# Inverse norms of k by logarithm, exponential and a Newton step, in a kernel of five engines with a written order

## The chip, the cores and the metric

The kernel runs on the 8 cores of one Trainium2 chip. Every core does the same program on its own two of the sixteen sequences, and no core talks to another. The metric is the device time of the slowest core in microseconds. Each core has five engines with instruction queues of their own, which run in order: TensorE (PE; its weight loads are shown as PEld), VectorE (DVE), ScalarE (ACT), GpSimd (POOL) and SyncE (SP, which here only issues DMAs).

## What is computed

A sequence of 256 tokens of 128 numbers goes through a "decoder" branch and through two layers with local attention and a gated feed-forward part; both branches meet at the end. Cut to what matters here:

```python
# decoder branch: masked softmax attention without projections of k and v, then tanh
out = tanh(concat([x, softmax(mask(x @ w_dec @ x.T)) @ x]) @ w_out.T + b_out)
# two layers, 8 heads of 64, windows of 64 tokens that see themselves and the window before
def l2norm(t):
    return t / clip(norm(t, axis=-1), 1e-12)
def layer(x):
    q, k, v = split(shift_token(x) @ wqkv, 3)
    q, k = l2norm(q) * q_scale, l2norm(k) * k_scale
    q, k = rotary_xpos(q, k)
    x = x + local_attention(q, k, v) @ wo
    h = layernorm(shift_token(x)) * g + b
    a, g = split(h @ w1 + b1, 2)
    return x + (a * gelu(g)) @ w2 + b2
```

The change concerns the factor 1 / norm(k), one number for each token and head.

## The kernel before

A core has two sequences of two tiles of 128 tokens, four tiles in each of two layers: tiles 0 to 3 are layer 0, tiles 4 to 7 layer 1 (tile n + 4 needs what tile n left). Each tile goes through about forty steps, and each step is a small function of one engine: its waits on semaphores, a few instructions, and the semaphore that it raises. The steps of k in a tile are:

- TensorE, `k_project`: k of the tile, 128 tokens x 512 (8 heads of 64), into a bank of PSUM. In layer 1 the product is made of three passes with split weights (`round_weights` on ScalarE and `split_weights` on GpSimd make them).
- ScalarE, `k_square`; VectorE, `k_sums` (sum of squares of each head) and `k_clip` (their clipped form, `k_ssq_c`, 128 x 8).
- GpSimd, `k_inverse` (lines 448 to 452): the inverse root of these 128 x 8 numbers as one power with exponent -0.5, into `k_rnorm`.
- VectorE, `k_rope` (two products with rotation tables); GpSimd, `k_sum` (L476, adds them) and `k_norm` (L482, multiplies by `k_rnorm`).
- TensorE, `k_transpose` (L988), ScalarE, `k_copy` (L571), then `scores` on TensorE.

q goes the same way (`q_inverse`, `q_sum`, `q_norm`, `q_transpose`, `q_copy`). After the scores come `max_even`/`max_odd` on VectorE, `exps_even`/`exps_odd` on ScalarE (L580, eight exponentials of 128 x 128 in a tile), `p_transpose`, `p_copy` (L589), `apply_values`, `norm_values`, `o_transpose`, `o_copy`, `output`, `x_add`, and the feed-forward part: `shift`, `ffn_stats`, `inverse_std` (GpSimd, two small dependent instructions, L436 and L438), `ffn_norm`, `norm_transpose`, `norm_copy`, `up` (three blocks), `gelu` (L616, three), `hidden`, `down`, `ffn_add`. `add_b2` on GpSimd (L491) prepares the residual. The decoder branch has steps of its own beside tiles 0 to 3, and `tanh` (L652) once for each sequence.

What sets the order is a table, `ORDER`: for each step a list with one number for each tile. Each engine sorts its own steps by these numbers and issues them in that order, so the table is the whole schedule. `keep_busy` (L904) are matmuls of zeros whose result nobody reads; they fill TensorE's queue early in the program.

ScalarE's functions need tables. In the kernel before, the build places a load of the right table ahead of an activation whose function is not in the current one; `exp_table` (L622) is an exponential of one number that does no work of its own and makes the build place such a load at a chosen point.

Of the kernel before, what the change touches and what calls it, by code (L numbers as in the profile page):

```python
# [35 lines left out]
QK_SCALE = 8.0  # L36
EARLY_VALUES = 2
# [13 lines left out]
        "keep_busy": [1, 2, 3, 4, 5, 6, 7, 8, 9, 11, 12, 13, 16, 17, 18, 19, 22, 23, 25, 28, 29, 30, 31, 34, 35, 37,  # L51
        38, 39, 40, 41, 42, 44, 45, 46, 48, 49, 56, 57, 62, 63, 71, 72, 78, 79, 81, 83, 84, 119, 120, 121],
        "x_transpose": [24, 47, 91, 101, 253, 308, 366, 419],
        "k_project": [32, 64, 103, 155, 260, 323, 379, 438],
        "q_project": [51, 85, 111, 138, 264, 319, 382, 427],
        "dec_tokens": [66, 144],
        "dec_query": [74, 127],
        "v_project": [59, 97, 132, 229, 304, 364, 395, 462],
# [2 lines left out]
        "q_transpose": [108, 141, 182, 233, 316, 368, 431, 470],
        "dec_context": [124, 185],
        "k_transpose": [117, 160, 198, 256, 325, 384, 445, 479],
        "scores": [129, 171, 207, 278, 336, 404, 451, 486],
        "p_transpose_even": [148, 193, 226, 309, 370, 434, 467, 510],
        "p_transpose_odd": [151, 201, 227, 312, 374, 442, 472, 517],
        "apply_values": [165, 211, 269, 332, 393, 457, 484, 525],
        "output": [189, 240, 290, 352, 423, 475, 499, 542],
        "shift": [196, 249, 300, 360, 430, 502, 513, 549],
        "norm_transpose": [209, 266, 318, 378, 455, 516, 532, 563],  # L70
        "up": [216, 221, 237, 274, 284, 287, 328, 330, 347, 387, 389, 402, 481, 483, 495, 523, 528, 538, 540, 546,
        551, 569, 571, 573],
        "down": [245, 295, 356, 412, 505, 553, 558, 581],
        "keep_busy_late": [576, 577, 580, 583],
        "exp_table": [415],
        "round_weights": [167, 238, 248],
# [1198 lines left out]
```

## Time and profile before

| | us |
|---|---|
| median of 3 runs (lowest, highest) | 120.03 (119.6, 132.97) |
| the profiled execution | 119.87 |
| its span on the slowest core, core 0 | 117.9 |
| spans of the eight cores | 116.4 to 117.9 |

The profile shows one execution. Its rows give, for each engine, instructions with a start and a duration; all times count from the start of the span. An engine is "idle" before an instruction when nothing of its own runs, and the row names what it was released by. Ends of matmuls are modelled, and matmuls overlap each other, so the chain of waits gives the pace of a row of matmuls better than their durations do.

### The profile page before, as it was taken

How to read it: one execution, taken by the hardware profiler on the slowest of the kernel's cores; microseconds unless marked ns; L12 is line 12 of the kernel's file. 1: busy time of each engine (PE TensorE's matmuls, PEld its weight loads, DVE VectorE, ACT ScalarE, POOL GpSimd, SP SyncE). 2: the span in 40 equal slices, each digit the busy share in tenths (PEclk: the TensorE clock that was granted, in tenths of full speed). 3: DMA queues.
4: the chain of work that ended last, by engine and by line, in shares of the span. 5: the costliest groups of instructions: out<-in, count | busy, mean ns of one | idle time of the engine just before them, and what ended most of it. 6: DMA issues, size and time to landing. Idle time of an engine off the chain costs nothing.

```text
span 117.9 us, 3193 instructions; the slowest of 8 cores (116.4 to 117.9 us)
## 1 busy us (share of the span) xinstructions
PE 107.5 (91%) x1121; PEld 85.3 (72%) x1122; DVE 79.8 (68%) x221; ACT 87.5 (74%) x217; POOL 78.9 (67%) x87
## 2 busy tenths in 40 slices
PE   6996999999997999999899999999699999989880
PEld 4562665867795878689788888778588977878650
DVE  1449688894887674599739955895992084564762
ACT  4044499679888599847999899899939979983440
POOL 0508999989998999879857993996899201601200
PEclk9999999999999999999999999999999999999999
DMA  4699985230000000300000004000000022000010
GB/s 66 149 274 315 321 276 175 67 83 0 8 0 0 6 0 4 86 6 3 0 0 6 3 0 90 8 0 0 0 6 0 0 47 49 0 28 0 3 45 22
DMA packets 3887, 6.32 MB, mean 54 GB/s; under 512 B 558, under 2 KB 1966, under 8 KB 3872
## 3 DMA queue, kind: packets, MB, share of 16 engines
q1 hardware_dynamic: 3872, 6.12, 18.8%
q8 instruction: 9, 0.15, 0.5%
q14 instruction: 6, 0.05, 0.2%
HBM read 4.79 MB, written 0.26 MB: 43 GB/s over the span
## 4 chain that ended last, share of the span: by engine, by line
PE 59%; ACT 9%; POOL 8%; DVE 7%; DMA 6%; issue 6%; SPq 2%; DVEq 0%; ACTq 0%; POOLq 0%
PE psum L934 7%; PE psum L1125 6%; DMA wqkv_sb<-in_wqkv 6%; PE psum L1056 4%; PE psum L1035 4%; PE psum L1134 3%; PE psum L1073 3%; ACT prob L580 3%; PE psum L939 3%; PE psum L1064 3%; PE psum L988 2%; PE psum L980 2%; PE psum L1057 2%; PE psum L1021 2%; PE psum L943 2%
## 5 line engine op out<-in xcount | busy, mean ns | idle before, releaser
L580 ACT ACTIVATE prob<-psum,nmax 128x128 f32<-128x128 f32 x64 | 17.5, 386 | 1.7 <-DVE nmax L775 1.5
L451 POOL TENSOR_TENSOR k_rnorm<-k_ssq_c,minus_half 128x8 f32<-128x8 f32 x8 | 13.1, 1644 | 6.7 <-DVE k_ssq_c L736 6.7
L1125 PE MATMUL psum<-hnT,w_sb 128*114 128x128 f32 (+1 forms) x96 | 13.8, 280 | 0.7 <-ACT hnT L604 0.7
L934 PE MATMUL psum<-wqkv_sb,hT 128*128 128x512 f32 x24 | 12.3, 605 | 1.0 <-DMA wqkv_sb<-in_wqkv 0.9
L457 POOL TENSOR_TENSOR q_rnorm<-q_ssq_c,minus_half 128x8 f32<-128x8 f32 x8 | 13.2, 1646 | 0.1
L1125 PEld LDWEIGHTS psum<-hnT,w_sb 128*114 128x114 f32 (+1 forms) x96 | 11.5, 178 | 2.0 <-ACT hnT L604 1.2
L436 POOL TENSOR_SCALAR var_eps<-mean_var 128x1 f32<-128x1 f32 x12 | 2.7, 222 | 14.9 <-DVE mean_var L696 14.9
L616 ACT ACTIVATE gl<-psum,b_sb 114x128 f32<-114x128 f32 (+1 forms) x24 | 8.5, 367 | 4.5 <-PE psum L1125 4.2
L463 POOL TENSOR_TENSOR qa<-qa,qb 128x512 f32<-128x512 f32 x8 | 10.2, 1271 | 2.1 <-DVE qb L759 2.1
L775 DVE TENSOR_REDUCE nmax<-psum 128x4 f32<-128x512 f32 x16 | 10.4, 681 | 1.0 <-PE psum L1026 0.9
L825 DVE SCALAR_TENSOR_TENSOR hidT<-psum,b_sb,gl 114x128 f32<-114x128 f32 (+1 forms) x24 | 7.8, 345 | 3.8 <-ACT gl L616 3.2
L476 POOL TENSOR_TENSOR ka<-ka,kb 128x512 f32<-128x512 f32 x8 | 10.2, 1277 | 0.0
L904 PE MATMUL psum<-warm 128*128 128x256 bf16 x50 | 8.8, 324 | 1.2 <-DVE warm L673 1.2
L1073 PE MATMUL psum<-wo_sb,oT 128*128 128x128 f32 x64 | 9.0, 283 | 0.8 <-ACT oT L596 0.8
L589 ACT ACTIVATE pT<-psum 128x512 f32<-128x512 f32 x16 | 9.7, 626 | 0.0
L1035 PE MATMUL psum<-ident,prob 128*128 128x128 f32 x64 | 9.2, 275 | 0.3 <-ACT prob L580 0.3
L1057 PE MATMUL psum<-v_sb,pT 128*64 128x65 f32 x128 | 9.2, 225 | 0.0
L904 PEld LDWEIGHTS psum<-warm 128*128 128x128 bf16 x50 | 5.7, 117 | 4.5 <-issue 1.7
L1073 PEld LDWEIGHTS psum<-wo_sb,oT 128*128 128x128 f32 x64 | 7.8, 191 | 1.5 <-ACT oT L596 1.4
L482 POOL TENSOR_TENSOR ka<-ka,k_rnorm 128x512 f32<-128x512 f32 x8 | 8.5, 1057 | 0.5
L469 POOL TENSOR_TENSOR qa<-qa,q_rnorm 128x512 f32<-128x512 f32 x8 | 8.3, 1043 | 0.5
L1026 PE MATMUL psum<-kT,qT 64*64 64x128 f32 x128 | 8.3, 269 | 0.0
(130 smaller groups left out, 302.8 us busy)
## 6 DMA issues: line engine op xcount, KB each, us to landing
wqkv_sb<-in_wqkv SPq DMA_DIRECT2D x6, 256.0 KB, 10.6
v_mid<-v_sb SPq DMA_DIRECT2D x8, 130.0 KB, 2.3
w_sb<-in_w SPq DMA_DIRECT2D x1, 682.0 KB
wo_sb<-in_wo SPq DMA_DIRECT2D x1, 512.0 KB, 10.3
late_sb<-in_late SPq DMA_DIRECT2D x1, 450.5 KB, 10.0
decode_sb<-in_decode SPq DMA_DIRECT2D x1, 448.0 KB, 7.9
rotate_sb<-in_rotate SPq DMA_DIRECT2D x2, 192.0 KB, 5.5
w_sb<-in_w SPq DMA_DIRECT2D x1, 342.0 KB
```

Of the source, the lines that this page charges most:

```text
L451: pool.tensor_tensor(k_rnorm[:, n % NT, :], k_ssq_c[:, n % 2], minus_half[:], ALU.pow).then_inc(k_rnorm_ready, 1)
L457: pool.tensor_tensor(q_rnorm[:, n % NT, :], q_ssq_c[:, n % 2], minus_half[:], ALU.pow).then_inc(q_rnorm_ready, 1)
L463: pool.tensor_tensor(qa[:, n % 2], qa[:, n % 2], qb[:, n % 2], ALU.add).then_inc(q_summed, 1)
L476: pool.tensor_tensor(ka[:, n % 2], ka[:, n % 2], kb[:, n % 2], ALU.add).then_inc(k_summed, 1)
L580: ins = act.activation(prob[:, n % 2, e, j * P:(j + 1) * P], S[e][:, j * P:(j + 1) * P], ACT.Exp, bias=nmax[:, n % 2, e, j:j + 1])
L775: dve.tensor_reduce(nmax[:, n % 2, e, :], S[e].rearrange("p (j k) -> p j k", j=4), AXX, ALU.max, negate=True).then_inc(nmax_ready, 1)
L904: pe.matmul(S_EVEN[:, 0:2 * P], warm[:, 0:P], warm[:, 0:2 * P], start=True, stop=True)
L934: pe.matmul(bank, hT[:, s, t * P:(t + 1) * P], wqkv_sb[:, 0, i], start=True, stop=True).then_inc(done, 1)
L1035: ins = pe.transpose(S[e][:, c * P:(c + 1) * P], prob[:, n % 2, e, c * P:(c + 1) * P], ident[:])
L1057: ins = pe.matmul(o[WIN:P], w[:, WIN:P], v_sb[:, u, h, :], start=True, stop=True)
L1073: ins = pe.matmul(O[:, 0:D], oT[:, n % 2, c, :], wo_sb[:, l, c, :], start=c == 0, stop=c == NCH - 1)
L1125: ins = pe.matmul(bank[0:H, cols], w1_sb[:, l, f], hnT[:, n % 2], start=True, stop=True)
```

## The change

`k_inverse` no longer takes a power. ScalarE makes a first guess of the inverse root, exp(-0.5 ln(s)), with two activations on 128 x 8 numbers (`k_ln`, `k_invert`), and GpSimd improves it with one Newton step, y (1.5 - 0.5 s y y), in four instructions, each of which waits for the one before. `q_inverse` stays a power. Tables are now loaded by hand with `with_tables`, ahead of the waits of the step that needs them; the set with both logarithm and exponential takes the place of the one for exponentials, and the step `exp_table` is gone. `ORDER` is new for nearly all steps of all engines; 2 of its lines are shown.

```diff
+EXP_SET = "natural_log_exp_and_others"
+GELU_SET = "gelu_and_others"
...
-        "split_weights": [197, 242, 262],
...
-        "k_inverse": [54, 140, 176, 225, 273, 349, 392, 454],
...
+        "split_weights": [251, 259, 273],
...
+        "k_inverse": [56, 142, 177, 230, 317, 374, 441, 484],
...
+            def newton_step(n, square, guess, dst, step):
+
+
+                y, (a, b, c) = guess[:, n % 2], [newton[:, j] for j in range(3)]
+                pool.tensor_tensor(a, square[:, n % 2], y, ALU.mult).then_inc(step, 1)
+                pool.wait_ge(step, 3 * n + 1)
+                pool.tensor_tensor(b, a, y, ALU.mult).then_inc(step, 1)
+                pool.wait_ge(step, 3 * n + 2)
+                pool.tensor_scalar(c, b, -0.5, 1.5, ALU.mult, ALU.add).then_inc(step, 1)
+                pool.wait_ge(step, 3 * n + 3)
+                return pool.tensor_tensor(dst[:, n % NT, :], c, y, ALU.mult)
+
             def k_inverse(n):
 
-                pool.wait_ge(k_ssq_ready, n + 1)
-                pool.tensor_tensor(k_rnorm[:, n % NT, :], k_ssq_c[:, n % 2], minus_half[:],
-                                   ALU.pow).then_inc(k_rnorm_ready, 1)
+                pool.wait_ge(k_guessed, n + 1)
+                newton_step(n, k_ssq_c, k_guess, k_rnorm, k_step).then_inc(k_rnorm_ready, 1)
...
+            def with_tables(name):
+
+                if loaded[-1:] != [name]:
+                    act.preload_act_table_set(name)
+                    loaded.append(name)
+
+            with_tables(EXP_SET)
...
+            def k_ln(n):
+
+                with_tables(EXP_SET)
+                act.wait_ge(k_ssq_ready, n + 1)
+                act.activation(k_log[:, n % 2], k_ssq_c[:, n % 2], ACT.Ln).then_inc(k_logged, 1)
+
+            def k_invert(n):
+
+                with_tables(EXP_SET)
+                act.wait_ge(k_logged, n + 1)
+                if n >= 2:
+                    act.wait_ge(k_rnorm_ready, n - 1)
+                act.activation(k_guess[:, n % 2], k_log[:, n % 2], ACT.Exp, scale=-0.5).then_inc(k_guessed, 1)
...
             def exps(n, e):
 
+                with_tables(EXP_SET)
...
             def gelu(n, j):
 
+                with_tables(GELU_SET)
...
-            def exp_table(_):
-
-                act.wait_ge(filled, 1)
-                act.activation(act_set[:, 1:2], act_set[:, 0:1], ACT.Exp)
-
```

The steps `tanh`, `silu_tanh` and `dec_exps` call `with_tables` in the same way. Three places of the new order are shown. On GpSimd at the end of layer 0, from the inverse of q of tile 3 on, before:

```order
L457 TENSOR_TENSOR q_rnorm<-q_ssq_c,minus_half 128x8
L463 TENSOR_TENSOR qa<-qa,qb 128x512
L469 TENSOR_TENSOR qa<-qa,q_rnorm 128x512
L451 TENSOR_TENSOR k_rnorm<-k_ssq_c,minus_half 128x8
L491 TENSOR_TENSOR x_res<-x_att,late_sb 128x128
L476 TENSOR_TENSOR ka<-ka,kb 128x512
L445 TENSOR_TENSOR wqkv_lo<-wqkv_sb,wqkv_hi 128x512
L482 TENSOR_TENSOR ka<-ka,k_rnorm 128x512
L436 TENSOR_SCALAR var_eps<-mean_var 128x1
```

The same place now, from the second GpSimd instruction of that tile's q (newton holds the values between the four small instructions, k_guess comes from ScalarE):

```order
L482 TENSOR_TENSOR qa<-qa,qb 128x512
L488 TENSOR_TENSOR qa<-qa,q_rnorm 128x512
L460 TENSOR_TENSOR newton<-k_ssq_c,k_guess 128x8
L462 TENSOR_TENSOR newton<-newton,k_guess 128x8
L464 TENSOR_SCALAR newton<-newton 128x8
L466 TENSOR_TENSOR k_rnorm<-newton,k_guess 128x8
L510 TENSOR_TENSOR x_res<-x_att,late_sb 128x128
L495 TENSOR_TENSOR ka<-ka,kb 128x512
L501 TENSOR_TENSOR ka<-ka,k_rnorm 128x512
L453 TENSOR_TENSOR wqkv_lo<-wqkv_sb,wqkv_hi 128x512 x2
L444 TENSOR_SCALAR var_eps<-mean_var 128x1
```

The split_weights (wqkv_lo) that stood ahead of k_norm of tile 3 stands behind it now, together with the second one.

On ScalarE in layer 1, from the last gelu of tile 3 to the exponentials of tile 5 (prob), before:

```order
L616 ACTIVATE gl<-psum,b_sb 113x128
L556 ACTIVATE v_sb<-psum 128x8x64
L622 ACT_TABLE_LOAD
L622 ACTIVATE act<-act 1x1
L596 ACTIVATE oT<-psum 128x512
L531 ACTIVATE hT_hi<-psum 64x128
L532 ACTIVATE hT_hi<-psum 64x128
L580 ACTIVATE prob<-psum,nmax 128x128 x8
```

The same place now (k_log and k_guess are those of tile 6):

```order
L640 ACTIVATE oT<-psum 128x512
L661 ACTIVATE gl<-psum,b_sb 113x128
L599 ACTIVATE v_sb<-psum 128x8x64
L525 ACT_TABLE_LOAD
L583 ACTIVATE k_log<-k_ssq_c 128x8
L591 ACTIVATE k_guess<-k_log 128x8
L560 ACTIVATE hT_hi<-psum 64x128
L561 ACTIVATE hT_hi<-psum 64x128
L624 ACTIVATE prob<-psum,nmax 128x128 x8
```

o_copy of tile 4 (oT) moved ahead of the last gelu, and the pair of tile 6 stands where the exponential of one number stood.

On ScalarE near the end, from o_copy of tile 6 to the first gelu of tile 5, before (s_all is the second tanh, pT the two p_copy of tile 7, hnT the norm_copy of tile 5):

```order
L596 ACTIVATE oT<-psum 128x512
L652 ACTIVATE s_all<-s_all 128x256
L616 ACTIVATE gl<-psum,b_sb 113x128
L580 ACT_TABLE_LOAD
L580 ACTIVATE prob<-psum,nmax 128x128 x8
L589 ACTIVATE pT<-psum 128x512
L604 ACTIVATE hnT<-psum,late_sb 128x128
L589 ACTIVATE pT<-psum 128x512
L657 ACTIVATE gate<-x_res 128x128
L616 ACT_TABLE_LOAD
```

The same place now:

```order
L640 ACTIVATE oT<-psum 128x512
L661 ACTIVATE gl<-psum,b_sb 113x128
L525 ACT_TABLE_LOAD
L624 ACTIVATE prob<-psum,nmax 128x128 x8
L633 ACTIVATE pT<-psum 128x512 x2
L648 ACTIVATE hnT<-psum,late_sb 128x128
L525 ACT_TABLE_LOAD
```

The tanh left this place for one behind the gelu of tile 5, and both p_copy of tile 7 stand ahead of norm_copy.

## Rows read from the trace of the kernel before

**Rows 1.** The page: span, and section 1, busy time of each engine
```profile
span 117.9 us, 3193 instructions; the slowest of 8 cores (116.4 to 117.9 us)
...
PE 107.5 (91%) x1121; PEld 85.3 (72%) x1122; DVE 79.8 (68%) x221; ACT 87.5 (74%) x217; POOL 78.9 (67%) x87
```

**Rows 2.** Busy time by stretch; columns are start and end, length, engines
```profile
11.00:36.00 25.00, 24.97 (x224) 17.97 (x225) 19.26 (x50) 19.41 (x57) 23.75 (x22) 1.00 0.38 120
36.00:48.00 12.00, 10.98 (x133) 9.11 (x133) 7.96 (x21) 10.11 (x26) 10.92 (x12) 1.00 0.07 17
48.00:93.00 45.00, 42.81 (x505) 36.31 (x504) 33.23 (x82) 38.48 (x92) 37.02 (x37) 1.00 0.04 10
93.00:118.00 25.00, 19.96 (x222) 16.64 (x221) 13.96 (x45) 15.41 (x37) 3.56 (x9) 1.00 0.09 23
```

**Rows 3.** Waits of PE, 11 to 114 us, the three longest: total, times, longest
```profile
PE psum L1009 <- ACT kT L571: 1.1, 1, 1.1
PE psum L934 <- DMA wqkv_sb<-in_wqkv: 0.9, 1, 0.9
PE psum L1009 <- ACT pT L589: 0.9, 1, 0.9
```

**Rows 4.** Chain of waits, 45 to 48 us: start, length, what
```profile
45.23 1.27 POOL wqkv_lo L445
46.50 1.01 POOL ka L482
...
47.65 0.63 PE psum L988 x4
```

**Rows 5.** Groups by line, POOL: busy us, mean ns, idle before
```profile
L451 POOL TENSOR_TENSOR k_rnorm<-k_ssq_c,minus_half 128x8 f32<-128x8 f32 x8 | 13.1, 1644 | 6.7 <-DVE k_ssq_c L736 6.7
...
L491 POOL TENSOR_TENSOR x_res<-x_att,late_sb 128x128 f32<-128x128 f32 x8 | 3.2, 413 | 5.0 <-DVE x_att L802 5.0
...
L436 POOL TENSOR_SCALAR var_eps<-mean_var 128x1 f32<-128x1 f32 x12 | 2.7, 222 | 14.9 <-DVE mean_var L696 14.9
```

**Rows 6.** Timeline of POOL, 3.9 to 4.9 us: start, length
```profile
3.98 0.22 POOL L436 TENSOR_SCALAR var_eps<-mean_var 128x1 f32<-128x1 f32 x1 [3.55 <-DVE mean_var L696]
4.29 0.57 POOL L438 TENSOR_TENSOR rstd<-var_eps,minus_half 128x1 f32<-128x1 f32 x1
```

**Rows 7.** Groups by line, ACT: round_weights and its smallest instructions
```profile
L518 ACT ACTIVATE wqkv_hi<-wqkv_sb 128x512 fp32r<-128x512 f32 x3 | 1.9, 637 | 0.0
...
L633 ACT ACTIVATION_READ_ACCUMULATOR dp<-psum,d_nmax 128x1 f32 x4 | 0.8, 206 | 0.0
...
L622 ACT ACTIVATE act<-act 1x1 f32<-1x1 f32 x1 | 0.2, 203 | 0.0
```

**Rows 8.** Chain of waits, 11 to 24 us, one of its rows of fillers
```profile
14.72 0.55 PE psum L904 x5
```

**Rows 9.** Timeline of ACT, norm_copy of tile 0, with the idle time before
```profile
39.51 0.46 ACT L604 ACTIVATE hnT<-psum,late_sb 128x128 f32<-128x128 f32 x1 [1.72 <-PE psum L1109]
```

**Rows 10.** Chain of waits, 80 to 86 us
```profile
80.40 1.40 ACT prob L580 x6
...
84.73 0.61 ACT kT L571
...
85.69 0.41 PE psum L1009 x4
```

**Rows 11.** Timeline of ACT, 96.5 to 102 us
```profile
96.87 0.41 ACT L652 ACTIVATE s_all<-s_all 128x256 f32<-128x256 f32 x1
97.18 0.36 ACT L616 ACTIVATE gl<-psum,b_sb 113x128 f32<-113x128 f32 x1
97.55 1.28 ACT L580 ACT_TABLE_LOAD   x1
...
101.34 0.52 ACT L604 ACTIVATE hnT<-psum,late_sb 128x128 f32<-128x128 f32 x1
101.77 0.60 ACT L589 ACTIVATE pT<-psum 128x512 f32<-128x512 f32 x1
```

More of the change, by code:

```diff
@@ L50 @@
 ORDER = {
[L51 to L58, printed above, removed]
@@ L59 @@
-        "dec_scores": [93, 161],
-        "dec_transpose": [105, 178],
[L61 to L76, printed above, removed]
@@ L89 @@
-        "exps_even": [137, 187, 215, 299, 359, 424, 461, 504],
-        "exps_odd": [142, 194, 222, 305, 363, 429, 466, 509],
-        "p_copy_even": [156, 200, 246, 317, 381, 439, 476, 515],
-        "p_copy_odd": [159, 205, 258, 326, 385, 446, 478, 521],
-        "tanh": [459, 498],
-        "o_copy": [183, 232, 285, 348, 418, 471, 496, 539],
-        "norm_copy": [212, 270, 320, 380, 458, 519, 535, 566],
-        "gelu": [230, 236, 241, 279, 288, 292, 340, 342, 351, 394, 397, 405, 485, 488, 500, 530, 533, 541, 544, 550,
@@ new lines @@
+        "dec_context": [137, 190],
+        "k_transpose": [118, 161, 201, 264, 334, 388, 457, 495],
+        "scores": [130, 166, 212, 294, 361, 416, 467, 502],
+        "p_transpose_even": [148, 199, 236, 329, 383, 448, 482, 524],
+        "p_transpose_odd": [151, 204, 240, 332, 385, 451, 488, 527],
+        "apply_values": [172, 221, 278, 345, 398, 469, 501, 534],
+        "output": [195, 248, 314, 369, 432, 491, 513, 552],
+        "shift": [207, 258, 322, 378, 440, 516, 525, 562],
+        "norm_transpose": [220, 276, 340, 397, 464, 533, 543, 577],
@@ new lines @@
+        "up": [227, 229, 246, 282, 284, 292, 346, 350, 358, 401, 403, 414, 475, 477, 510, 538, 541, 548, 550, 558,
+        564, 584, 586, 589],
+        "down": [254, 301, 375, 423, 520, 566, 572, 597],
+        "keep_busy_late": [575, 592, 593, 596],
+        "round_weights": [211, 215, 245],
+        "token_shift": [26, 60, 94, 116, 265, 312, 386, 434],
+        "k_square": [36, 97, 131, 188, 274, 324, 396, 459],
+        "dxw_copy": [71, 150],
+        "q_square": [54, 80, 106, 164, 279, 331, 408, 446],
@@ new lines @@
+        "p_copy_odd": [159, 208, 261, 336, 392, 455, 494, 530],
+        "tanh": [275, 555],
+        "o_copy": [191, 241, 309, 359, 415, 487, 511, 549],
+        "norm_copy": [222, 280, 343, 399, 466, 536, 546, 578],
+        "gelu": [239, 247, 249, 285, 287, 295, 351, 354, 364, 406, 410, 417, 505, 506, 512, 542, 551, 553, 557, 563,
+        568, 588, 591, 595],
+        "silu_tanh": [547, 581, 583, 600],
+        "in_stats": [10, 14, 70, 74],
+        "in_norm": [21, 25, 84, 99],
+        "hT_rest": [268, 316, 390, 439],
@@ new lines @@
+        "tables": [33, 46, 226, 231],
+        "k_rope": [52, 102, 145, 196, 277, 328, 400, 463],
+        "k_sums": [43, 108, 156, 205, 300, 356, 425, 468],
+        "k_clip": [45, 112, 160, 209, 304, 360, 428, 472],
+        "q_sums": [66, 114, 117, 170, 291, 338, 421, 456],
+        "dec_bias": [76, 154],
+        "q_clip": [69, 121, 124, 180, 299, 341, 424, 462],
+        "q_rope": [61, 89, 126, 189, 281, 342, 412, 450],
+        "dec_max": [98, 167],
+        "dec_inverse": [132, 184],
+        "dec_add": [141, 202],
```

105 lines of the change are left out of this document (54 added, 51 removed).

## The prediction

> **What bounds the kernel now.** Start with the page's head: TensorE is busy 107.5 of 117.9 us, ScalarE 87.5, GpSimd 78.9 [rows 1]. No single engine looks full, so the next view is the busy time by stretch [rows 2]. The cuts are mine: 11 us is where the third weight block has landed, 36 to 48 is the hand-over from layer 0 to layer 1, 93 is where the last k is ready for its scores. TensorE is busy 24.97 of 25 us in the first stretch, 10.98 of 12 in the second, 42.81 of 45 in the third. GpSimd is nearly full too, but only up to 48 us (23.75 of 25, then 10.92 of 12); in layer 1 it has 8 us of air and hardly any work after 93. ScalarE has 6.5 us of air in layer 1.
>
> So three engines run close together, and TensorE sets the pace. The waits of TensorE say the same: between 11 and 114 us its eight groups of waits add up to 5.4 us, of which 0.9 is the DMA of a weight block that this change doesn't touch [rows 3], the three longest being shown. None of the eight names GpSimd. What can be won is therefore a few us at most, and work taken off GpSimd counts only where GpSimd's lateness shows as a hole on TensorE. The clearest such place is the end of layer 0: the chain goes split_weights, k_norm of tile 3, and k_transpose of tile 3 follows 0.14 us later [rows 4].
>
> By the Trainium skill ("Perfetto Trace Analysis", section "Identifying the Most-Contended Engine") matmul busy time is no measure of TensorE's headroom, because matmuls are pipelined; the busy share of weight loads is the better one, here 72%. By that reading over a quarter of TensorE is free and relief on GpSimd would pass through; that is the first rival below. The short waits of TensorE speak against it.
>
> **GpSimd's part.** Eight k_inverse powers of 1.644 us each [rows 5] become four small dependent instructions. The trace has no 128x8 multiply on GpSimd. The nearest rows are an add of one column, 0.222 us, and an add of 128 columns, 0.413 us [rows 5]; a dependent pair starts 0.31 us apart (3.98 to 4.29) [rows 6], so 0.09 us goes into the hand-over. Lower end: 4 x 0.222 + 3 x 0.09 = 1.16 us. Upper end: 4 x 0.413 + 3 x 0.09 = 1.92 us, which is 0.28 worse than the power. Eight columns are near to one, so I take 1.16: 0.48 us saved per tile, 3.9 us in eight. Between the ends lie -3.9 and +2.2 us of GpSimd time; a multiply cheaper than the one-column add would save more, at most another 0.5 per tile if it took half.
>
> By the Trainium skill ("GPSIMD Engine Reference", section 3.1) an add of 2048 columns takes 4497 ns at 2.6 cycles per element, which leaves some 60 ns for the dispatch; an estimate from it is 0.08 us for eight columns, about 0.6 us for the four with their hand-overs, and 1.0 us saved per tile. No row here shows an instruction of GpSimd so short outside the memsets. By it the sum would be about 0.3 us lower, since TensorE caps what comes through.
>
> **ScalarE's part.** A Ln and an Exp of 128x8 per tile come on, sixteen instructions. Nearest rows: an Exp of one element 203 ns, an accumulator read of 128x1 206 ns [rows 7]. The Exp waits for the Ln, so a pair costs from 0.20 (the two hidden in each other and in their neighbours by half) to 0.59 us (2 x 0.203 + 2 x 0.09, the hand-over as seen on GpSimd). I take 0.4, near the middle, as neighbours overlap at one side of the pair: 3.2 us in eight. Off goes the one-element Exp (0.2). The table loads stay ten in number and alternate at the same tiles, so they cost nothing new; that they no longer wait for the first semaphore of their activation is worth at most the 0.3 us of idle time that the trace has ahead of the loads.
>
> **The stretches.** *11 to 36 us.* GpSimd reaches k_norm of tile 2 earlier: two cheaper inverses (1.0) and two idle gaps ahead of q_sum1 and k_inverse1 that go because q_rope1 and k_clip1 are issued earlier. The k pair of tile 0 gains nothing: its Ln and Exp take about what the power did, and token_shift of tile 1 now stands behind them, but the third weight block lands later than that anyway [rows 3]. TensorE can follow only as far as its stream has fillers: 12 keep_busy matmuls at 0.11 us lie in its chain here [rows 8], 1.3 us. Half of it is my choice: -0.6, bounds 0 and -1.3.
>
> *36 to 48 us.* The first split_weights moves behind k_norm of tile 3, which takes 1.27 us from ahead of it, and the second one another 1.27 [rows 4]; two inverses ahead of it are cheaper. What k_transpose of tile 3 made TensorE wait goes, a part of the 1.0 us of holes of this stretch (12 minus 10.98) [rows 2]. What is late next is the token shift of tile 4 behind it, which hangs on gelu, the table load and the exponentials of tile 2. There ScalarE gets two round_weights and the pair of tile 3 into the 1.72 us that it sat idle ahead of norm_copy of tile 0 [rows 9]: 2 x 0.64 [rows 7] + 0.4 = 1.7 us, just covered; if not, they push those exponentials. I take -0.4, bounds -1.0 (all of those holes) and +0.4 (the pair in full).
>
> *48 to 93 us.* GpSimd has air, so its saving is worth nothing here; ScalarE's five pairs (tiles 3 to 7, 2.0 us) count where ScalarE leads the chain, from 80 to 85.7 us: exponentials, k_copy, then scores of tile 6 [rows 10]. The pair of tile 6 stands ahead of those exponentials (+0.4) but the one-element Exp is gone (-0.2); the pair of tile 7 splits the exponentials of tile 6 (+0.4 at that place), and the decoder's first tanh leaves the place ahead of them (-0.3). The waits of the Ln for k_clip are covered in tiles 4 to 6 by the table load of 1.28 us in front. I take +0.4; bounds -1.1 (half of TensorE's 2.2 us of holes) and +3.0 (five pairs at 0.59).
>
> *93 us to the end.* The second tanh leaves the path between o_copy of tile 6 and the last exponentials (96.87 to 97.18, 0.31 us), and the odd p_copy of tile 7 goes ahead of norm_copy of tile 5 (101.34 to 101.77, 0.43 us) [rows 11], so that apply_values of tile 7 can start earlier, ahead of up5.0. Together at most -0.74; I take -0.65, the tail behind is a plain chain.
>
> Sum: -0.6 - 0.4 + 0.4 - 0.65 = -1.25. The profiled execution took 119.87 us (span 117.9 and 2.0 around it), 0.16 under the median of the runs; so **118.6 us**. About 2% (2.4 us) is what a measurement of this kernel can tell from no change: this lies inside.
>
> **Rivals.** *First, the relief passes through.* If the holes of TensorE really come from late q and k, the fillers of the first stretch (-1.3), the holes of the second (-1.0), half of those of the third (-1.1) and the tail (-0.74) go: -4.1, 115.7 us. For it: GpSimd's 95% up to 36 us and 91% up to 48. Against: no wait of TensorE names GpSimd, and the largest ones name ScalarE, which gets more work.
>
> *Second, ScalarE becomes the bound (slower).* ScalarE works in order. Where k_clip comes after ScalarE has reached its Ln, everything behind stands: the exponentials, the copies of q and k, and so the scores. Place: tiles 3 to 7, whose ScalarE is busy 38.48 of 45 us. Price: pair at 0.59 plus a stall of 0.3 per tile, five times 4.5 us, less the tail and 0.8 from the first stretches: +3.0, 122.9 us. It decides once a pair with its stall exceeds the air of ScalarE per tile, 6.5 / 5 = 1.3 us, or falls into 80 to 85.7 us, where there is none. Against: k_clip is issued well ahead in every tile, or a table load covers it.
>
> *Third, nothing arrives.* TensorE's stream in its new order needs as long as before, and what GpSimd saves turns into idle time there: the tail alone, less the pairs of tiles 6 and 7, leaves about 119.5 us.
>
> **How the numbers follow.** Forecast 0.43, first rival 0.25, second 0.12, third 0.20. The range runs from the first rival's 115.8 to 121.8, which cuts off most of the second. The likeliest case alone spans 117.4 to 119.6. Faster by over 2% (under 117.6): the first rival and a sliver of the forecast, 0.30. Slower by over 2% (over 122.4): most of the second, 0.10. Within: 0.60.
>
> **What would show it.** In the profile of the changed kernel: the four small GpSimd instructions starting within 1.1 to 1.2 us per tile, Ln and Exp near 0.2 us each; ten loads of 1.28 us; GpSimd idle up by about 4 us, mostly after 48 us; k_transpose of tile 3 no longer following its k_norm directly; ScalarE's busy time up by about 3 us; idle time of ScalarE ahead of a Ln near nothing. Wrong I would be if TensorE's waits fall below 2 us (first rival), if ScalarE sits idle ahead of its Ln and TensorE's waits for kT grow past 2 us (second), or if the granted clock, 1.00 in all stretches now [rows 2], falls where the fillers moved.

## The result and the profile after

The changed kernel takes 120.37 us (median; 120.0 to 120.84), the kernel before 119.67 in the same comparison: ratio 1.0068, 95% interval 1.0046 to 1.0091. It is slower by 0.7 to 0.8 us where 1.25 us less was forecast. By 2% that is no difference; by its interval it is a small loss. Some executions run some per cent slower, with a lower granted clock on a part of the cores, and all ratios and traces here are of the others. The two executions that were profiled lie closer together than the medians, 119.87 us before and 120.00 after, the fastest of its ten.

The page of the changed kernel, span and busy times, against [rows 1]:

```profile
span 118.2 us, 3237 instructions; the slowest of 8 cores (117.1 to 118.2 us)
...
PE 107.5 (91%) x1121; PEld 85.2 (72%) x1122; DVE 81.2 (69%) x220; ACT 90.0 (76%) x232; POOL 72.3 (61%) x111
```

GpSimd lost 6.6 us of work, ScalarE gained 2.5, and TensorE has the same 1121 matmuls and the same 107.5 us. Busy time by stretch, columns as in [rows 2]:

```profile
11.00:36.00 25.00, 24.76 (x223) 17.78 (x222) 20.62 (x49) 20.27 (x61) 22.11 (x28) 1.00 0.39 114
36.00:48.00 12.00, 11.12 (x136) 9.37 (x134) 7.71 (x22) 10.95 (x28) 9.73 (x15) 1.00 0.05 10
48.00:93.00 45.00, 42.66 (x503) 36.03 (x503) 33.46 (x82) 38.92 (x98) 34.21 (x50) 1.00 0.05 12
93.00:118.00 25.00, 19.86 (x220) 16.40 (x219) 13.77 (x45) 15.47 (x37) 3.16 (x8) 1.00 0.09 23
```

GpSimd (the last engine column) is lighter in every stretch, and TensorE (the first) is as busy as it was. The granted clock is 1.00 throughout, so the clock explains nothing. Waits of TensorE from 11 to 114 us, against [rows 3]:

```profile
PE psum L1151 <- DVE hn L741: 1.5, 4, 0.5
PE psum L976 <- DMA wqkv_sb<-in_wqkv: 0.7, 1, 0.7
...
PE psum L1051 <- ACT pT L633: 0.4, 1, 0.4
...
PE psum L981 <- ACT hT_hi L561: 0.4, 1, 0.4
...
PE psum L1098 <- ACT kT L614: 0.2, 1, 0.2
```

The two long waits of before (kT 1.1, pT 0.9) are down to 0.2 and 0.4, four waits for the norm of the feed-forward part (hn) have come, and all ten groups add up to 5.6 us, against 5.4 before. The holes have moved; their sum has not. GpSimd is named in none of them, as before.

The new work itself, in the timelines of GpSimd and of ScalarE (start, length, idle time before in brackets):

```profile
31.51 0.20 POOL L460 TENSOR_TENSOR newton<-k_ssq_c,k_guess 128x8 f32<-128x8 f32 x1
31.79 0.20 POOL L462 TENSOR_TENSOR newton<-newton,k_guess 128x8 f32<-128x8 f32 x1
32.08 0.20 POOL L464 TENSOR_SCALAR newton<-newton 128x8 f32<-128x8 f32 x1
32.36 0.20 POOL L466 TENSOR_TENSOR k_rnorm<-newton,k_guess 128x8 f32<-128x8 f32 x1
32.52 1.27 POOL L495 TENSOR_TENSOR ka<-ka,kb 128x512 f32<-128x512 f32 x1
...
37.92 0.22 POOL L444 TENSOR_SCALAR var_eps<-mean_var 128x1 f32<-128x1 f32 x1 [1.41 <-DVE mean_var L738]
...
44.03 1.04 POOL L501 TENSOR_TENSOR ka<-ka,k_rnorm 128x512 f32<-128x512 f32 x1
45.03 2.50 POOL L453 TENSOR_TENSOR wqkv_lo<-wqkv_sb,wqkv_hi 128x512 fp32r<-128x512 f32 x2
```

```profile
22.61 0.23 ACT L583 ACTIVATE k_log<-k_ssq_c 128x8 f32<-128x8 f32 x1
22.87 0.21 ACT L591 ACTIVATE k_guess<-k_log 128x8 f32<-128x8 f32 x1
...
79.35 0.21 ACT L583 ACTIVATE k_log<-k_ssq_c 128x8 f32<-128x8 f32 x1 [0.33 <-DVE k_ssq_c L778]
```

Four instructions of 0.20 us, 0.28 to 0.29 apart, take 1.01 us from the first to the next step (1.18 in tile 3, where two of them are longer), where the power took 1.64 [rows 5]. What GpSimd saves up to 37 us it then spends waiting: 1.41 us for the statistics of tile 0.

Where the time went is read best from one core's own clock, since the cores start their first k_transpose anywhere from 18.9 to 20.4 us before and from 19.2 to 20.3 after. From k_transpose of tile 0 on all cores of a kernel run alike, to about 0.1 us in these two. The table holds differences of starts from the timelines, each a median over the eight cores (so that a row's sum can be off by 0.03). A column's name is the step at which its stretch ends: the first matmul of the scores of a tile, the first gelu of tile 0, shift and norm_transpose of tile 7, and the end of VectorE's last instruction.

```
from k_transpose 0 to:  scores 2  gelu 0  scores 5  scores 7  shift 7  norm_transp. 7   end | all
before                    17.53    5.59    32.92     18.03    13.14        2.92        5.38 | 95.51
after                     17.44    5.82    33.20     17.88    12.91        3.36        5.37 | 95.99
```

So 0.48 us are lost inside, in these places: 0.23 at the hand-over between the layers, 0.28 up to scores of tile 5, 0.44 between shift and norm_transpose of tile 7; won are 0.15 from scores 5 to 7, 0.23 behind, and 0.09 at the beginning, which four other runs of the same beginning (17.53 or 17.54) do not show; against them the loss inside is nearer to 0.57. The rest of the 0.8 us lies in when the cores start and how far the slowest is off. That part is not settled.

### The profile page after: what moved, and what is told of

It reads as the page before. It is cut to its first block, busy times and chain, and to the rows that moved or that the text cites. A ratio compares the mean times of both kernels' runs of the same rounds, so it can differ in the third digit from the quotient of the medians.

```text
span 118.2 us, 3237 instructions; the slowest of 8 cores (117.1 to 118.2 us)
## 1 busy us (share of the span) xinstructions
PE 107.5 (91%) x1121; PEld 85.2 (72%) x1122; DVE 81.2 (69%) x220; ACT 90.0 (76%) x232; POOL 72.3 (61%) x111
## 4 chain that ended last, share of the span: by engine, by line
PE 62%; DVE 11%; ACT 9%; issue 6%; DMA 6%; SPq 2%; POOL 1%; DVEq 0%; ACTq 0%; POOLq 0%
PE psum L1167 10%; PE psum L1098 6%; DMA wqkv_sb<-in_wqkv 6%; PE psum L976 6%; PE psum L1077 4%; PE psum L1115 4%; PE psum L1106 3%; PE psum L1176 3%; ACT prob L624 2%; PE psum L981 2%; PE psum L983 2%; PE psum L1022 2%; PE psum L985 2%; PE psum L1051 2%; PE psum L1063 2%
```

## The experiments

Their stages, in the columns of the table above:

```
cheap_old_order           17.53    5.59    33.08     18.03    13.14        2.93        5.38 | 95.65
newton_old_order          18.35    5.92    34.26     18.27    14.28        3.19        5.38 | 99.65
pow_new_order             17.78    5.83    33.20     18.74    12.92        3.28        5.38 | 97.12
double_pair               17.54    5.83    33.39     17.99    13.19        3.28        5.38 | 96.59
tail_fix                  17.53    5.82    33.18     17.89    13.15        3.18        5.38 | 96.14
norm7_first               17.53    5.83    33.19     17.89    12.92        3.19        5.89 | 96.44
handover_fix              17.53    6.09    33.19     17.90    12.91        3.36        5.38 | 96.36
both_fixes                17.54    6.10    33.19     17.88    13.15        3.18        5.38 | 96.43
k3_later                  17.71    6.15    35.20     17.89    12.92        3.36        5.38 | 98.62
k3_and_norm7              17.80    6.15    35.21     17.89    12.92        3.19        5.90 | 99.08
one_wait_act              17.53    5.82    33.19     17.90    12.92        3.27        5.38 | 96.01
one_wait_each             17.53    5.83    33.19     17.89    12.91        2.98        5.33 | 95.66
longer_queue_old_order    17.53    5.59    32.92     18.02    13.14        3.18        5.38 | 95.75
tanh_alone_old_order      17.53    5.59    32.90     18.03    12.95        2.93        5.38 | 95.29
tanh_pcopy_old_order      17.53    5.59    32.92     18.02    13.87        2.93        5.37 | 96.24
```

### Is relief on GpSimd worth anything?

The kernel before in its old order, with the power of k_inverse replaced by a multiply (the inverse root is left out):

```diff
-                                   ALU.pow).then_inc(k_rnorm_ready, 1)
+                                   ALU.mult).then_inc(k_rnorm_ready, 1)
```

> Old order, k_inverse a plain 128x8 multiply in place of the power (the inverse root is left out, the output is not the reference's). Takes 1.4 us off GpSimd in each of eight tiles and adds nothing to ScalarE. Theory 1 (TensorE's stream sets the time, GpSimd's relief reaches nothing): 119.4 to 119.9 us, GpSimd's busy time down by 11 us, TensorE's waits as before. Theory 2 (the relief is worth something and ScalarE's new work ate it): 117.5 to 118.5 us.

Ratio 1.0019 (1.0003 to 1.0034). Its page:

```profile
PE 107.6 (91%) x1122; PEld 85.4 (72%) x1122; DVE 80.9 (69%) x221; ACT 87.4 (74%) x217; POOL 67.4 (57%) x87
```

GpSimd sheds 11.5 us, more than any Newton step could give, and nothing gets shorter: not one stage of the table, and the one up to scores 5 is 0.16 longer. This is the decisive run. In the old order the change has nothing to win on GpSimd. Even where GpSimd stood in the chain, at split_weights [rows 4], its relief ends in a longer wait for round_weights of ScalarE, whose result split_weights needs (core 4, before and then here):

```profile
44.40 1.27 POOL L445 TENSOR_TENSOR wqkv_lo<-wqkv_sb,wqkv_hi 128x512 fp32r<-128x512 f32 x1 [0.16 <-ACT wqkv_hi L518]
...
44.13 1.27 POOL L445 TENSOR_TENSOR wqkv_lo<-wqkv_sb,wqkv_hi 128x512 fp32r<-128x512 f32 x1 [1.14 <-ACT wqkv_hi L518]
```

The new arithmetic in the old order, with k_ln and k_invert put where the sums of k are ready, and k_inverse of tiles 4 to 6 and k_norm of tile 6 moved back behind them:

```diff
+        "k_ln": [52.3, 135.3, 153.3, 218.3, 298.3, 355.3, 415, 455.3],
+        "k_invert": [52.6, 135.6, 153.6, 218.6, 298.6, 355.6, 415.5, 455.6],
-        "k_inverse": [54, 140, 176, 225, 273, 349, 392, 454],
+        "k_inverse": [54, 140, 176, 225, 312, 362, 429, 454],
-        "k_norm": [107, 149, 192, 250, 321, 375, 406, 473],
+        "k_norm": [107, 149, 192, 250, 321, 375, 430, 473],
-        "tanh": [459, 498],
+        "tanh": [405.5, 500.5],
```

> The new arithmetic in the order of before, with the fewest moves that keep ten table loads: Ln and Exp ahead of the exponentials that follow, k_inverse and k_norm of tiles 4 to 6 behind them, both decoder tanh behind a gelu. Theory 1: 119.2 to 119.9 us (the tanh that leaves the path ahead of the last exponentials gives 0.3). Theory 2: 120.5 to 122 us, since ScalarE's 3.3 us come on without the new order's care.

Ratio 1.0367 (1.0349 to 1.0385), 4.1 us lost inside: 0.8 where the Ln of tile 1 stands ahead of the first exponentials, 0.3 at the hand-over, 1.3 up to scores 5, 0.2 up to scores 7, 1.1 behind them, and 0.27 in the stage behind shift of tile 7. Both theories missed this. The first of these is the mechanism of the second rival, a Ln that ScalarE reaches before its k_clip:

```profile
24.08 0.21 ACT L583 ACTIVATE k_log<-k_ssq_c 128x8 f32<-128x8 f32 x1 [1.62 <-DVE k_ssq_c L778]
```

It is a price of my places, and shows that the pairs can't be dropped into the old order without care. The last 0.27 is explained below; what the stages between are made of was not followed up.

The other way round: the power back in the new order, without Ln and Exp.

```diff
-                newton_step(n, k_ssq_c, k_guess, k_rnorm, k_step).then_inc(k_rnorm_ready, 1)
+                pool.tensor_tensor(k_rnorm[:, n % NT, :], k_ssq_c[:, n % 2], minus_half[:],
+                                   ALU.pow).then_inc(k_rnorm_ready, 1)
...
-                act.activation(k_log[:, n % 2], k_ssq_c[:, n % 2], ACT.Ln).then_inc(k_logged, 1)
...
-                act.activation(k_guess[:, n % 2], k_log[:, n % 2], ACT.Exp, scale=-0.5).then_inc(k_guessed, 1)
```

> The new order with the power back in k_inverse, without Ln and Exp; the table loads stay where they are. Theory 1: like the changed kernel, 120.1 to 120.7 us, its 0.7 us come from the order alone. Theory 2: below 119.5 us, as ScalarE has 3.3 us less to do. If the new order needs the lighter GpSimd: 121 us or more.

Ratio 1.0251 (1.0215 to 1.0288). TensorE's waits now name GpSimd:

```profile
PE psum L1025 <- POOL ka L502: 1.2, 2, 0.7
```

The two waits are k_transpose of tiles 2 and 7, and the stages lose 0.25 to 0.34 up to scores 2 and 0.86 from scores 5 to 7. So the new order does lean on the lighter GpSimd, by 1.1 us inside; with the power it would be 1.6 us behind the old one. The new arithmetic and the new order belong together, and together they come back to 0.5 us short of the old pair. Between its two waits this run is instructive in another way: counted from scores of tile 2, the first product of layer 1 and the scores of tiles 4, 5 and 6 start within 0.03 us of the changed kernel's, with neither the pairs nor the Newton steps. What the changed kernel loses there, 0.23 and 0.28 us, is the order's.

### Is ScalarE's added work the cost?

Every Ln and Exp twice, the second into a spare tile, in the changed kernel:

```diff
+                act.activation(spare[:, 0, n % 2], k_ssq_c[:, n % 2], ACT.Ln).then_inc(spared, 1)
                 act.activation(k_log[:, n % 2], k_ssq_c[:, n % 2], ACT.Ln).then_inc(k_logged, 1)
...
+                act.wait_ge(spared, n + 1)
+                act.activation(spare[:, 1, n % 2], spare[:, 0, n % 2], ACT.Exp, scale=-0.5)
```

> The changed kernel with each Ln and each Exp done twice (the first result goes to a spare buffer), which puts about 2 us more on ScalarE over eight tiles. Theory 1: 120.3 to 120.9 us, hidden in ScalarE's waits. Theory 2: 121.5 to 123 us.

Ratio 1.0086 (1.006 to 1.0112), 0.2% over the changed kernel; inside 0.60 us for eight more pairs, under 0.08 each, and 0.2 of that lies at the end, where a standstill told of below moves. But the second pair runs beside the first: in layer 1 both together hold ScalarE for 0.46 us where one holds it for 0.35, and its busy time rises by 1.1 us (91.1 after 90.0), not by the 2 expected. So this run prices a tenth of a us per tile, not a whole pair. That the pairs are not the cost is shown better by pow_new_order, which is no faster without them in any of the stages up to scores 5. ScalarE as the new bound at the price forecast, the second rival, falls: the whole loss is under a us, and of the five Ln of tiles 3 to 7 one waits (0.33 us).

### What costs 0.44 us at the end?

First theory: VectorE's order. half_answer and gated_sum of tile 0 and a filler stand behind shift of tile 7 in the new order; here they go back:

```diff
-        "keep_busy_late": [575, 592, 593, 596],
+        "keep_busy_late": [577.5, 592, 593, 596],
-        "half_answer": [567, 580, 582, 601],
-        "gated_sum": [576, 585, 587, 602],
+        "half_answer": [554.5, 580, 582, 601],
+        "gated_sum": [556.5, 585, 587, 602],
```

> The changed kernel, with three small DVE and TensorE steps at the end put back where the old order has them: half_answer and gated_sum of tile 0 ahead of x_add of tile 7 (so no longer ahead of the last hidden blocks of tile 6), the first late filler behind norm_transpose of tile 7. Theory A (the end loses 0.43 us because ffn_norm of tile 7 stands behind these steps in DVE's queue): ffn_norm of tile 7 starts 0.4 us earlier after x_add of tile 7, and the kernel is at the time of before, 119.9 us where the changed kernel is 120.4 and before 119.7: ratio to before 1.002 to 1.004. Rival B (the last gelu of tile 6 is late for a reason on TensorE or ScalarE, not for DVE's order): nothing moves, ratio 1.007.

Ratio 1.0136 (1.0093 to 1.0178). norm_transpose comes 0.18 earlier after shift, but x_add of tile 7 now waits for the moved steps and shift is 0.24 later. The last gelu of tile 6 is as late as in the changed kernel. Second try: ffn_add of tile 5, ffn_norm and norm_transpose of tile 7 ahead of the last hidden block of tile 6 (here and below, where many entries of ORDER move, a step's tile stands in brackets).

```diff
-        ffn_add[5] 573, ffn_norm[7] 574, norm_transpose[7] 577
+        ffn_add[5] 570.3, ffn_norm[7] 570.6, norm_transpose[7] 571.5
```

> The changed kernel, with ffn_add of tile 5 and ffn_norm of tile 7 ahead of the last hidden block of tile 6 in VectorE's queue, and norm_transpose of tile 7 ahead of down of tile 6 and of the first late filler in TensorE's. Measured by the time from k_transpose of tile 0 to the last instruction, median of the cores, which the start of the kernel does not disturb (95.51 us before, 95.99 after). Theory A (the end loses 0.43 us because ffn_norm of tile 7 waits in VectorE's queue behind a hidden block whose gelu comes 0.27 us late, and the filler adds to it): norm_transpose of tile 7 starts 3.0 us after shift of tile 7 instead of 3.36, and 0.3 to 0.45 us comes through: 95.55 to 95.7. Rival B (down of tile 6, now behind it, ends later and takes the place): 96.0.

Ratio 1.0072 (1.0046 to 1.0099): again 0.17 there, and 0.5 lost behind, as down of tile 6 is now late. The theory of the queue's order fell. What stayed in every trace was a standstill that no wait explains. The end of before (core 0; TensorE's last up block of tile 6, its gelu on ScalarE, then VectorE's last two hidden blocks of tile 6, ffn_add and ffn_norm):

```profile
108.40 0.69 PE L1125 MATMUL psum<-hnT,w_sb 128*113 128x128 f32 x4
...
109.19 0.37 ACT L616 ACTIVATE gl<-psum,b_sb 113x128 f32<-113x128 f32 x1 [1.06 <-PE psum L1125]
...
109.34 0.61 DVE L825 SCALAR_TENSOR_TENSOR hidT<-psum,b_sb,gl 114x128 f32<-114x128 f32 x2 [0.28 <-issue]
109.87 0.29 DVE L834 TENSOR_TENSOR x_res<-psum,x_res 128x128 f32<-128x128 f32 x1
110.08 0.40 DVE L699 TENSOR_SCALAR hn<-psum,mean_var,rstd 128x128 f32<-128x128 f32 x1
```

The same place of after (core 6):

```profile
108.28 0.69 PE L1167 MATMUL psum<-hnT,w_sb 128*113 128x128 f32 x4
...
109.35 0.37 ACT L661 ACTIVATE gl<-psum,b_sb 113x128 f32<-113x128 f32 x1 [1.34 <-PE psum L1167]
...
109.75 0.35 DVE L867 SCALAR_TENSOR_TENSOR hidT<-psum,b_sb,gl 113x128 f32<-113x128 f32 x1 [0.32 <-ACT gl L661]
110.18 0.29 DVE L876 TENSOR_TENSOR x_res<-psum,x_res 128x128 f32<-128x128 f32 x1
110.38 0.40 DVE L741 TENSOR_SCALAR hn<-psum,mean_var,rstd 128x128 f32<-128x128 f32 x1
```

The gelu starts 0.79 us after the start of its row of matmuls before and 1.07 after, on every core. And in double_pair, where ScalarE's queue is longer, the gap sits elsewhere:

```profile
102.81 1.28 ACT L527 ACT_TABLE_LOAD   x1
104.38 0.37 ACT L666 ACTIVATE gl<-psum,b_sb 114x128 f32<-114x128 f32 x1 [0.29 <-issue]
...
109.23 0.37 ACT L666 ACTIVATE gl<-psum,b_sb 113x128 f32<-113x128 f32 x1 [1.06 <-PE psum L1172]
...
110.26 0.29 DVE L881 TENSOR_TENSOR x_res<-psum,x_res 128x128 f32<-128x128 f32 x1 [0.28 <-issue]
```

Counted in the built programs, with the semaphore instructions, the late instruction is always the same one of its queue:

```
engine    nr.   kernel         instruction                       queue's length
ScalarE   313   after          gelu of tile 6, last              327
ScalarE   313   double_pair    gelu of tile 5, first             343
ScalarE    -    before         (never reached)                   306
VectorE   317   before         hidden of tile 6, second          351
VectorE   317   after          ffn_add of tile 5                 350
VectorE   317   norm7_first    ffn_norm of tile 7                350
VectorE   317   double_pair    ffn_add of tile 5                 350
```

Two runs above fit the count as well: in newton_old_order the 313th is that gelu, and it starts 1.08 us after its matmuls, which is the 0.27 left open there; in pow_new_order ScalarE's queue ends at 305, and it is 0.79. If the position decides, one instruction more must move the gap onto the semaphore instruction ahead of the gelu, where ScalarE is idle anyway. one_wait_act adds a wait that is met already; one_wait_each adds one in VectorE's queue too:

```diff
                 act.wait_ge(k_ssq_ready, n + 1)
+                if n == 0:
+                    act.wait_ge(k_ssq_ready, n + 1)
...
                 dve.wait_ge(k_ssq_summed, n + 1)
+                if n == 0:
+                    dve.wait_ge(k_ssq_summed, n + 1)
```

> The changed kernel, with one more semaphore instruction early in ScalarE's queue: a wait in tile 0 that is met already and computes nothing. Theory A (each queue stands still for about 0.28 us once, where it comes to a fixed instruction: the 313th of ScalarE and the 317th of VectorE, counted from 1 in the built program; in the changed kernel that is the last gelu of tile 6, right behind the wait for its matmul; the old order's ScalarE queue has only 306 instructions and never gets there): with one instruction more the place moves to the wait itself, where ScalarE is idle for a microsecond anyway. The gelu starts 0.79 us after its matmul instead of 1.07, norm_transpose of tile 7 comes 0.2 to 0.27 us earlier, 95.7 to 95.8 us from k_transpose of tile 0 to the end instead of 95.99. Rival B (the gelu is late through an operand, a bank or VectorE): nothing moves, 95.99.

> The same, with one more met wait early in VectorE's queue too. Theory A: VectorE's 317th instruction is now the wait ahead of ffn_add of tile 5 and no longer that addition itself, so that its standstill lies beside the hidden block that runs before: another 0.16 us, norm_transpose of tile 7 starts 2.9 to 3.0 us after shift of tile 7 as it does before the change (2.92; 3.36 in the changed kernel), 95.55 to 95.65 us from k_transpose of tile 0 to the end, ratio to before 1.001 to 1.005. Rival B: 95.99.

With ScalarE's wait alone (ratio 1.0046, 1.0019 to 1.0072), core 4:

```profile
108.87 0.37 ACT L663 ACTIVATE gl<-psum,b_sb 113x128 f32<-113x128 f32 x1 [1.06 <-PE psum L1169]
...
109.91 0.29 DVE L878 TENSOR_TENSOR x_res<-psum,x_res 128x128 f32<-128x128 f32 x1 [0.28 <-issue]
```

The gelu is back at 0.79 us after its matmul, as theory A said, but only 0.09 of the stage comes through, not 0.2 to 0.27, and none of the whole (96.01; the 0.09 is lost again at the beginning, 17.53): VectorE's own gap, until now half hidden behind the late gelu, stands bare. With both (ratio 1.0033, 1.0007 to 1.0059), core 0:

```profile
109.21 0.37 ACT L663 ACTIVATE gl<-psum,b_sb 113x128 f32<-113x128 f32 x1 [1.06 <-PE psum L1171]
...
109.89 0.29 DVE L880 TENSOR_TENSOR x_res<-psum,x_res 128x128 f32<-128x128 f32 x1
```

Both gaps are gone, the stage takes 2.98 us (2.92 before, 3.36 after), and two instructions that compute nothing make the changed kernel 0.33 us faster inside. The counter-test lengthens ScalarE's queue in the kernel before, with no other edit; in the built program two met waits share one instruction, so 42 make 21 (306 instructions become 327):

```diff
+            for _ in range(42):
+                act.wait_ge(filled, 1)
             for step, item in in_order({
```

> The kernel before, with 21 more semaphore instructions (waits that are met at once) at the start of ScalarE's queue, while it waits for its first data: nothing else is changed. They make the last gelu of tile 6 the 313th instruction of the queue, behind the wait for its matmul. Theory A: that gelu now starts 1.07 us after its matmul instead of 0.79, norm_transpose of tile 7 comes 0.25 to 0.28 us later, 95.76 to 95.8 us from k_transpose of tile 0 to the end instead of 95.51, though no arithmetic was added. Rival B: 95.51.

```profile
111.26 0.37 ACT L616 ACTIVATE gl<-psum,b_sb 113x128 f32<-113x128 f32 x1 [1.34 <-PE psum L1127]
```

The gelu stands at 1.07 us, the stage at 3.18 (+0.26), the inside at 95.75 (95.76 to 95.8 expected). Its ratio, 1.0196 (1.0167 to 1.0225), holds a second effect, at the start: the first table load, which ran while ScalarE waited for its first data, now comes behind that wait (core 5, before and then here).

```profile
1.50 1.28 ACT L531 ACT_TABLE_LOAD   x1 [1.50 <-DVE minus_half L680]
...
6.15 1.28 ACT L531 ACT_TABLE_LOAD   x1 [6.15 <-PE psum L928]
```

The first k_transpose comes at 20.9 us where it came at 19.4 (medians). All stages between it and shift of tile 7 are those of before to 0.01 us, so that this has no part in the 0.26. The position is shown to be the cause.

### What costs 0.23 us at the hand-over?

In the new order k_project of tile 3 stands ahead of tile 0's attention output; shift of tile 0 comes 1.32 us later than before, and its norm 1.07 (medians, counted from k_transpose of tile 0; this is the wait of 1.41 us above). First try: let what is ready go ahead of norm_transpose and norm_copy of tile 0.

```diff
-        apply_values[1] 221, v_project[3] 232, exps_even[2] 224
+        apply_values[1] 219.5, v_project[3] 226, exps_even[2] 221.5
```

> The changed kernel, with apply_values of tile 1 ahead of norm_transpose of tile 0 on TensorE, v_project of tile 3 ahead of up of tile 0, and the even exponentials of tile 2 ahead of norm_copy of tile 0 on ScalarE: what is ready goes first at the hand-over, so that nobody waits for the late norm of tile 0. Theory A (the 0.3 us lost between the layers is the wait for the norm of tile 0, whose statistics now come after those of k of tile 3): TensorE's wait of 0.34 us ahead of norm_transpose of tile 0 goes, the exponentials of tile 2 start 0.3 us earlier, and 0.2 to 0.4 us comes through: ratio 1.003 to 1.005. Rival B (what follows is paced by the feed-forward part of tile 0, and that is later still in this order by about 0.7 us): ratio 1.008 to 1.013.

> Both of these edits of the changed kernel together. By theory A for both: they add, ratio 0.998 to 1.001, the time of before. If only the end is as I think: 1.002 to 1.009. If neither: 1.007 or more.

Inside 96.36; together with tail_fix's edits 96.43 (ratio 1.0117, 1.0084 to 1.015; handover_fix gave no interval). Rival B: the copy of the norm now splits the exponentials and pushes the table load and the first gelu back by 0.27 more. Second try: k of tile 3 behind shift of tile 0, with its steps on the other engines.

```diff
-        k_project[3] 181, k_square[3] 188, k_sums[3] 205, k_clip[3] 209, k_rope[3] 196
+        k_project[3] 208, k_square[3] 208.5, k_sums[3] 218.2, k_clip[3] 218.4, k_rope[3] 223.4
-        inverse_sums[1] 233, norm_values[1] 234, tables[3] 231, k_ln[3] 214, k_invert[3] 216
+        inverse_sums[1] 223.1, norm_values[1] 223.2, tables[3] 251.5, k_ln[3] 222.3, k_invert[3] 222.6
```

> The changed kernel, with k_project of tile 3 put behind shift of tile 0 on TensorE (in the new order it stands ahead of o_transpose of tile 0), and the steps of k of tile 3 on ScalarE and VectorE after it accordingly; norm_values of tile 1 then stands ahead of k_rope of tile 3. Theory A (the hand-over loses 0.25 us because tile 3's k is made early, for which nobody waits, ahead of tile 0's attention output, so that ffn_norm of tile 0 and the exponentials of tile 2 behind it are late): from k_transpose of tile 0 to the first gelu of tile 0 it takes 23.0 us or less instead of 23.3 (23.1 before), k_norm of tile 3 still ends ahead of its k_transpose, and 0.2 to 0.5 us comes through: 95.5 to 95.8 from k_transpose of tile 0 to the end. Rival B (the place is paced by TensorE's stream, so that the order of these steps is worth nothing): 96.0; if k of tile 3 is now late: 96.3 or more.

> Both of these edits together. If both of theory A hold they add: 95.1 to 95.4 from k_transpose of tile 0 to the end, ratio to before 0.997 to 1.000. If one holds: 95.55 to 95.8. If neither: 96.0 or more.

Ratios 1.0332 (1.028 to 1.0383) and 1.0375 (1.0323 to 1.0426). TensorE's timeline (core 4):

```profile
42.73 1.13 PE L976 MATMUL psum<-wqkv_sb,hT 128*128 128x512 f32 x2 [1.56 <-DVE kb L810]
```

That is v_project of tile 3, in the bank that k of tile 3 must leave first. My belief that nobody waits for the early k was wrong. That the 0.23 us are the late norm is read from the trace, where the copy of the norm, the exponentials of tile 2, a table load and the first gelu follow each other on ScalarE; neither run that undid a part of it got them back. Whether another order has both was not tried.

### The tail's two moves, each in the old order

The second tanh behind the last gelu of tile 5; then the odd p_copy of tile 7 ahead of norm_copy of tile 5 as well:

```diff
-        "tanh": [459, 498],
+        "tanh": [459, 541.5],
```

```diff
-        p_copy_odd[7] 521
+        p_copy_odd[7] 518.5
```

> The kernel before, with one step moved: the second tanh of the decoder from ahead of the last exponentials to behind the last gelu of tile 5, as the change does. Theory A (the part of the tail that was forecast rightly, 0.31 us): the exponentials of tile 7 start 0.3 us earlier and stay so, ratio 0.997 to 0.998, 119.3 to 119.4 us where before is 119.7. Rival B (the end is paced by something else, so that it gives nothing): ratio 1.000.

> The kernel before, with both moves of the tail that were forecast at -0.65 us: the second tanh behind the last gelu of tile 5 (alone it gave 0.22) and the odd p_copy of tile 7 ahead of norm_copy of tile 5. If the second is worth its forecast, 94.9 us from k_transpose of tile 0 to the end; if it is worth nothing, since the product behind it waits for up of tile 5 or for norm_copy, 95.3 or more.

The tanh alone: 118.99 us, ratio 0.9977 (0.996 to 0.9994), 0.22 us inside: the one version faster than both kernels. With p_copy: ratio 1.0046 (1.0027 to 1.0065), 0.95 us worse than with tanh alone. TensorE (core 4) shows why:

```profile
101.60 0.69 PE L1125 MATMUL psum<-hnT,w_sb 128*114 128x128 f32 x4 [1.04 <-ACT hnT L604]
```

up of tile 5 waits for norm_copy, which stands behind p_copy, which waits for TensorE's transposes.

## Why the prediction was wrong, by its own steps

Three terms failed: that the relief reaches TensorE up to 36 us (-0.6), that an earlier k_norm of tile 3 shortens the hand-over (-0.4), and that the tail is a plain chain (-0.65). From k_transpose of tile 0 to the end the four stretches came out at -0.09, +0.23, +0.13 and +0.21, a loss of 0.48 us.

**What bounds the kernel: right, and not followed to its end.** TensorE's stream paces; its holes sum to 5.6 us after 5.4. No hole named GpSimd, which already said what cheap_old_order then showed.

**11 to 36 us, -0.6: wrong, measured 0.0 to -0.09.** The step that failed is that TensorE could follow "only as far as its stream has fillers". Fillers stand in the queue and run whether GpSimd is early or late: the groups of keep_busy hold 50 matmuls in both kernels. Relief can't remove them, so they were no room for it.

**36 to 48 us, -0.4: wrong, measured +0.23.** k_norm of tile 3 does start at 44.03, ahead of both split_weights (in [rows 4] at 46.50, behind the first), and k_transpose of tile 3 no longer follows it. But the next wait, for the token shift of tile 4, was named in the prediction and priced by ScalarE's new work alone, not by the chain that leads to it. The chain before (core 0), from the first gelu of tile 0 over the token shift to the first product of layer 1, and the same with TensorE's wait after (core 6):

```profile
43.52 0.37 ACT L616 ACTIVATE gl<-psum,b_sb 114x128 f32<-114x128 f32 x1
...
47.82 0.28 ACT L532 ACTIVATE hT_hi<-psum 64x128 fp32r<-64x128 f32 x1
...
48.35 0.47 PE L939 MATMUL psum<-wqkv_hi,hT_hi 128*128 128x512 f32 x1
```

```profile
43.50 0.37 ACT L661 ACTIVATE gl<-psum,b_sb 114x128 f32<-114x128 f32 x1
...
47.32 0.60 PE L1030 MATMUL psum<-ident,ka 128*128 128x128 f32 x4
...
48.33 0.47 PE L981 MATMUL psum<-wqkv_hi,hT_hi 128*128 128x512 f32 x1 [0.40 <-ACT hT_hi L561]
```

From that gelu to that product it takes 4.83 us in both kernels. Counted from k_transpose of tile 0, k_norm of tile 3 starts 2.28 us earlier, its k_transpose 0.17 earlier, and the product 0.14 later (medians): k_norm stood beside this chain and not ahead of it. The 0.23 come in ahead of the gelu, by the trace with tile 0's late norm, which I had not looked for.

**48 to 93 us, +0.4: right in sign, too large.** 0.28 - 0.15 = 0.13 up to scores 7. One Ln of layer 1 waited for k_clip, 0.33 us, where I saw all of them covered by table loads. pow_new_order loses the same 0.28 up to scores 5 without any Ln or Exp, so it is the order's and not ScalarE's work; it was not taken apart further.

**93 us to the end, -0.65: wrong, measured +0.21.** tanh is worth 0.22 (0.31 forecast). p_copy is worth next to nothing here (13.14 to 12.91, and 12.95 with the tanh alone) and costs 0.95 us in the old order: "a plain chain" overlooked norm_copy and the table load. And 0.44 came on that no view of the profile of before could show, 0.38 of it from ScalarE's 313th instruction and VectorE's 317th (3.36 to 2.98 in one_wait_each).

**Sizes.** Newton: 1.01 us instead of 1.16; Ln and Exp 0.21 to 0.23 each as forecast; ten loads of 1.28. By the Trainium skill ("GPSIMD Engine Reference", section 3.1) 0.08 us was estimated for an instruction; the trace has 0.20 and disagrees. By the Trainium skill ("Perfetto Trace Analysis", section "Identifying the Most-Contended Engine") the busy share of weight loads tells TensorE's headroom. The 72% here were taken for room through which relief would pass; cheap_old_order, where it does not, speaks against that reading.

**Rivals.** The third, that nothing arrives, is nearest: it is what happened to the relief, but it kept the tail's gain, and its 119.5 us were a gain still. The second priced stalls at the Ln at 0.3 us in five tiles; layer 1 has one.

## What to carry to other kernels

Before a cheaper operation is worked out, make it nearly free and look at the time: here a run with GpSimd relieved of 11.5 us won nothing, and none of TensorE's waits had named GpSimd. When a new order closes a long wait, look for the next one on the same engine, follow the chain that leads to it and price it whole, and sum all holes: 5.4 us became 5.6 in other places. When a few tenths can't be explained by any wait, count the instructions of the queue up to the gap, in a second kernel too.

## What the hardware showed unexpectedly

A standstill of about 0.28 us belongs to a position in the queue, not to an instruction: ScalarE's 313th and VectorE's 317th of the built program. It lies behind the wait of the instruction ahead, so that idle time in that wait doesn't hide it, and one met wait more moves it to where it is hidden. In longer_queue_old_order it costs 0.26 us without any work. By the Trainium skill ("Runtime: NRT & Kernel Launch", section "Instruction fetch mechanics") instructions are fetched in blocks of 256, and crossing a block's edge is mostly hidden; such an edge would fit a fixed position. But 313 and 317 are no multiples of 256, so instructions ahead of the built program would have to count as well. The runs show the position and not its mechanism, and the standstill was not hidden: 0.28 us of ScalarE's time in the changed kernel.
